# A fused Mamba and mixture kernel on eight cores: the deep memory scanned state by state, and the mixture's work at other steps

**Profiler page.** How to read it: one execution, slowest core, us unless ns; L and a number is a source line. 1 busy time by engine, 2 the same in 40 slices (tenths; PEclk the granted TensorE clock), 3 DMA queues, 4 the chain that set the end, 5 groups by cost and what they waited for, 6 DMA issues and landing times.

```text
span 118.7 us, 1128 instructions; the slowest of 8 cores (114.5 to 118.7 us)
## 1 busy us (share of the span) xinstructions
PE 97.9 (82%) x249; PEld 43.2 (36%) x249; DVE 95.9 (81%) x153; ACT 72.3 (61%) x177; POOL 70.1 (59%) x99
## 2 busy tenths in 40 slices
PE   3999999899999999989719993965880299999950
PEld 2445434246433233423213331411210237666450
DVE  0456957779999999999999939399999999994340
ACT  1206187999999576999101599999608999400000
POOL 4343986351299896449499999998004486652000
PEclk9999988888888888888885687588555558888887
DMA  3984000029996005999991009100000000000011
GB/s 87 189 235 137 1 0 2 13 55 88 238 196 177 1 3 61 111 120 176 175 250 57 0 27 103 47 0 0 0 0 0 3 0 3 6 0 0 0 46 56
DMA packets 6071, 7.90 MB, mean 67 GB/s; under 512 B 2092, under 2 KB 3587, under 8 KB 6060
## 3 DMA queue, kind: packets, MB, share of 16 engines
q1 hardware_dynamic: 5752, 7.39, 32.6%
q10 hardware_dynamic: 308, 0.39, 1.0%
HBM read 7.47 MB, written 0.31 MB: 66 GB/s over the span
## 4 chain that ended last, share of the span: by engine, by line
PE 37%; ACT 22%; DVE 21%; issue 15%; POOL 1%; DVEq 0%; POOLq 0%
PE y L1167 11%; ACT w_decay L720 7%; ACT ring L736 6%; DVE bu L966 6%; DVE ring L985 5%; PE bu L1083 4%; DVE w_decay L975 3%; PE bu L1041 3%; PE bu L1050 2%; DVE dt L1008 2%; PE post_bank L1178 2%; PE pre_bank L1178 2%; PE pre_bank L1199 1%; PE post_bank L1199 1%; DVE hid L991 1%
## 5 line engine op out<-in xcount | busy, mean ns | idle before, releaser
L661 POOL TENSOR_TENSOR hc<-ring,C_all 128x512 f32<-128x512 f32 x31 | 39.0, 1271 | 22.5 <-DVE ring L985 22.4
L985 DVE TENSOR_TENSOR_SCAN ring<-ring,w_decay,bu 128x512 f32<-128x512 f32 x32 | 39.6, 1263 | 4.0 <-ACT ring L736 2.1
L1167 PE MATMUL y<-hc,early_s 128*128 128x512 f32 x64 | 41.9, 766 | 0.0
L736 ACT ACTIVATE ring<-dt,early_s 128x512 f32<-128x512 f32 x32 | 20.7, 709 | 0.1
L966 DVE TENSOR_TENSOR bu<-dtu,spread 128x512 f32<-128x512 f32 x32 | 20.4, 683 | 0.0
L1056 PE MATMUL spread<-split_BC,pick 128*128 128x512 bf16 x16 | 6.9, 452 | 14.1 <-DVE bu L966 14.1
L1167 PEld LDWEIGHTS y<-hc,early_s 128*128 128x128 f32 x64 | 14.3, 237 | 11.5 <-issue 9.7
L729 ACT ACTIVATE w_input<-dt,early_s 128x76 f32<-128x76 f32 (+7 forms) x32 | 12.7, 398 | 4.6 <-DVE w_decay L975 4.6
L975 DVE TENSOR_TENSOR_SCAN w_decay<-w_decay,w_input 128x228 f32<-128x228 f32 (+3 forms) x8 | 11.4, 1469 | 0.1
L1056 PEld LDWEIGHTS spread<-split_BC,pick 128*128 128x128 bf16 x16 | 1.6, 103 | 24.3 <-DVE bu L966 22.3
L720 ACT ACTIVATE w_decay<-dt,early_s 128x56 f32<-128x56 f32 (+7 forms) x32 | 10.2, 400 | 0.0
(11 more groups left out here) (178 smaller groups left out, 148.1 us busy)
## 6 DMA issues: line engine op xcount, KB each, us to landing
C_all<-BC_rows SPq DMA_DIRECT2D x8, 512.0 KB, 12.2
late_s<-late SPq DMA_DIRECT2D x1, 704.0 KB
B_near<-BC_rows SPq DMA_DIRECT2D x1, 392.0 KB, 11.8
B_deep<-BC_rows SPq DMA_DIRECT2D x1, 300.0 KB, 5.1
x_tok<-x SPq DMA_DIRECT2D x1, 256.0 KB, 4.4
out<-x_tok SPq DMA_DIRECT2D x2, 128.0 KB, 2.7
B_near<-BC_rows SPq DMA_DIRECT2D x1, 224.0 KB, 7.2
early_s<-early ACTq DMA_DIRECT2D x1, 192.0 KB, 3.3
```

The lines of the kernel that those rows point to most:

```text
L661: pool.tensor_tensor(hc[:, k % HC_SLOTS, :], ring[:, k % RING, :], C_all[:, n % C_SLOTS, :], ALU.mult).then_inc(S["hc_done"], 1)
L736: act.activation(ring[:, k % RING, :], dt[:, h, OWN], ACT.Exp, scale=A[:, h * NS + s:h * NS + s + 1]).then_inc(S["dA_done"], 1)
L985: dve.tensor_tensor_scan(ring[:, k % RING, :], ring[:, k % RING, :], bu[h][:, :], enters, ALU.mult, ALU.add).then_inc(S["h_done"], 1)
L1167: pe.matmul(y[k % DC][:, :], ident, hc[:, k % HC_SLOTS, :], start=False, stop=False, skip_group_check=True).then_inc(S["hc_used"], 1)
```

**Starting point.**

| what | value |
|---|---|
| median of three runs | 119.61 us (119.46 to 119.81) |
| the profiled execution's own time | 120.71 us |
| its span, slowest core (all cores) | 118.7 us (114.5 to 118.7) |
| TensorE busy, and mean granted clock of the slowest core | 97.9 us, 82%; 0.779 |
| VectorE busy | 95.9 us, 81% |
| ScalarE busy | 72.3 us, 61% |
| GpSimd busy | 70.1 us, 59% |
| chain that ended last, by engine | PE 37%, ACT 22%, DVE 21%, issue 15% |

**Reference program.**

```python
xn = layernorm(x)                                   # x: [2, 2048, 128]
# Mamba branch, 256 channels, 16 states
dA = exp(dt_t[..., None] * A)
h  = dA * h + (dt_t * u_t)[..., None] * B_t[:, None, :]
y_t = einsum('bds,bs->bd', h, C_t)                  # then y = (y + u_c * D) * silu(z), out = y @ W_out.T
# mixture branch, 8 experts of 64 hidden units, the best 2 of them, and one shared expert
gate = normalised sigmoid scores of the best 2
h = gelu(xn @ W1 + b1); expert_out = sum_e gate_e * (h_e @ W2_e + b2_e)
shared = gelu(xn @ Ws1 + bs1) @ Ws2 + bs2
x = x + mamba(xn) + expert_out + shared
```

**Patch.** The tables put the mixture's work at other steps. VectorE scans the deep memory as ten short scans, each pair directly in front of the first step of its state. GpSimd multiplies the deep inputs at steps 15, 17, 19, 21 and 23. ScalarE's exponent sums no longer wait for the scans of the deep memory: their elementwise output, which nobody reads, goes for those states to buffers that are free by then. PE is TensorE, ACT ScalarE, DVE VectorE, POOL GpSimd in the names of the tables.

```diff
--- before.py
+++ after.py
@@ -105,10 +105,10 @@
-PE_AT = {'x_dbl': 2, 'dt0': 4, 'dt1': 4, 'ffn0': 7, 'ffn1': 8, 'ffn2': 12, 'ffn3': 12, 'shared': 12, 'gatesT': 16, 'gate0': 17, 'gate1': 18, 'gate2': 20, 'gate3': 20, 'experts': (23, 24, 26, 28), 'flag': 30}
-ACT_AT = {'window1': 5, 'logits': 4, 'silu': 5, 'x_dbl': 10, 'dt': 13, 'window2': 15, 'gelu': 17, 'gates': 18, 'window3': 19, 'gatesT': 20}
-DVE_AT = {'route': 5, 'dt': 13, 'asked': 29, 'gate': (21, 21, 22, 23)}
-POOL_AT = {'window1': 2, 'window2': 5, 'gating': 11, 'dt': 14, 'window3': (15, 16, 17, 18, 19)}
+PE_AT = {'x_dbl': 2, 'dt0': 4, 'dt1': 4, 'ffn0': 7, 'ffn1': 8, 'ffn2': 10, 'ffn3': 10, 'shared': 10, 'gatesT': 14, 'gate0': 15, 'gate1': 15, 'gate2': 18, 'gate3': 19, 'experts': (21, 21, 21, 21), 'flag': 30}
+ACT_AT = {'window1': 5, 'logits': 4, 'silu': 5, 'x_dbl': 10, 'dt': 13, 'window2': 15, 'gelu': 17, 'gates': 18, 'gatesT': 19, 'window3': 20}
+DVE_AT = {'route': 5, 'dt': 13, 'asked': 29, 'gate': (17, 18, 20, 21)}
+POOL_AT = {'window1': 2, 'window2': 5, 'gating': 11, 'dt': 14, 'window3': (15, 17, 19, 21, 23)}
 DEEP_ROWS_AT = 4
@@ -723,10 +723,19 @@
             def window_exponents():
-                act.wait_ge(S["w_scanned"], DC * len(GROUPS))
+                def spare(h, s):
+                    if s >= DEEP_STATES:
+                        return window(w_input, h, s)
+                    if s > 1:
+                        first = (WIN[2] + WIN[3] + WIN[4]) * h + sum(WIN[2:s])
+                        return e_rows_sb[:, :, :].rearrange("p c t -> p (c t)")[:, first:first + WIN[s]]
+                    return (soft, relu)[h][:, :, :].rearrange("p c t -> p (c t)")[:, WIN[0] * s:WIN[0] * s + WIN[s]]
+
+                act.wait_ge(S["deep_dt"], 1)
+                act.wait_ge(S["w_scanned"], DC * NEAR_GROUPS)
                 for h in range(DC):
                     for s in range(NS):
-                        act.activation(window(w_input, h, s), dt[:, h, OWN0 - WIN[s]:OWN0], ACT.Copy,
+                        act.activation(spare(h, s), dt[:, h, OWN0 - WIN[s]:OWN0], ACT.Copy,
                                        scale=A[:, h * NS + s:h * NS + s + 1], accum_out=exponent[:, h, s:s + 1]).then_inc(S["exponent_done"], 1)
             def decay(k):
@@ -967,6 +976,14 @@
+            def deep_scan(s):
+                n = GROUPS[DEEP].index(s)
+                for h in range(DC):
+                    dve.wait_ge(S["w_decay_done"], DC * DEEP + h + 1)
+                    dve.wait_ge(S["w_input_done"], W_INPUTS[NEAR_GROUPS - 1] + n + 1)
+                    at = window(w_decay, h, s)
+                    dve.tensor_tensor_scan(at, at, window(w_input, h, s), 0.0, ALU.mult, ALU.add).then_inc(S["w_scanned"], 1)
+
             def window_scan(g):
                 ahead, last = AT[GROUPS[g][0]], AT[GROUPS[g][-1]] + 1 + WIN[GROUPS[g][-1]]
                 for h in range(DC):
@@ -978,7 +995,7 @@
             def scan(k):
                 s, h = state_of(k)
                 g = [n for n, g in enumerate(GROUPS) if s in g][0]
-                dve.wait_ge(S["w_scanned"], DC * g + h + 1)
+                dve.wait_ge(S["w_scanned"], DC * (g + (GROUPS[DEEP].index(s) if g == DEEP else 0)) + h + 1)
                 dve.wait_ge(S["dA_done"], k + 1)
                 dve.wait_ge(S["bu_done"], k + 1)
                 enters = w_decay[:, h, AT[s] + WIN[s]:AT[s] + WIN[s] + 1]
@@ -997,8 +1014,10 @@
                 if k % DC == 0:
                     for h in range(DC):
                         input_term(k + h)
-                if k in first_of:
+                if k in first_of and first_of[k] != DEEP:
                     window_scan(first_of[k])
+                if k % DC == 0 and state_of(k)[0] in GROUPS[DEEP]:
+                    deep_scan(state_of(k)[0])
                 scan(k)
                 part = k - DVE_AT["route"]
                 if 0 <= part < ROUTE_PARTS:
```

**Estimate beforehand.** VectorE and TensorE were taken to limit in turn. VectorE's last scan ending 4.0 - 1.0 - 0.3 = 2.7 us earlier plus 3.0 us at the end gave 5.7, taken as 5.4 us: 114.2 us, range 112.7 to 116.3.

**Effect.** Slower: a run takes 2.9% more time than it did.

The changed kernel takes 123.18 us (median of four runs, 122.64 to 123.56) against 119.71 us in the same comparison: a ratio of 1.0288, 95% interval 1.0247 to 1.0328, that is 3.5 us slower.

The account below looks back on a forecast made before the run.

Parts of the forecast that it names:

- Step 1: VectorE's deep-memory scans: ten separate scans have the columns of the two long ones, plus 0.3 us for more starts.
- Step 2: VectorE before its last scan: both waits for ScalarE go, 4.0 us, less 1.0 us for a new gate-product wait.
- the waits of 1.91 and 2.08 us for decay factors: VectorE before the 18th and 20th steps' scans: both waits for ScalarE were to go, 4.0 us together.
- the new waits for gate products: VectorE: the first gate product stands right behind a state sum VectorE needs; 1.0 us charged for a new wait.
- Step 3: TensorE's end: one product (about 0.8 us) and one sum (about 1.2 us) replace 4.96 us, 3.0 us less.
- the backlog: TensorE's last sum ended 4.96 us behind VectorE's last scan; expert groups at step 21 were to let TensorE keep up.
- its strongest rival: TensorE runs bunched experts and last sums at the lower clock; time stays near 120.3 us; same 0.02, slower 0.03.

**Why the prediction was wrong.**

The prediction was 114.2 us, 5.4 us less than before; measured were 123.18 us against 119.71 us. It had three terms. The price of the scans failed, and the other two had part of the mechanism and a wrong size.

**The main cause.** The new places put GpSimd's product for the deep memory's state 0 across VectorE's scans of state 3, and leave TensorE so little to do in front of its last work that this runs at the lower clock. With that product moved two steps earlier (and state 1's one step) and three idle-filling matmuls added on TensorE, the same kernel took 119.16 us, 4.0 us less than the changed kernel, and 0.9965 of the kernel before (0.9925 to 1.0005). The move is worth 1.7 us (120.86 to 119.16 us, both with the matmuls), the matmuls 2.3 us (123.18 to 120.86 us; 2.0 us by the ratios).

**Step 1, "the ten separate scans have the columns of the two long ones, and I add 0.3 us for more starts".** This failed. It took equal columns for equal time and didn't ask what GpSimd does meanwhile. The scans took 9.88 us on core 5, against 7.11 us there before and 6.11 us on the core that gave the price. One pair of 160 columns had 3.55 us of them; it took 0.86 us with the scans split and every place as before, where the big product was over. The term of 0.3 us for more starts was too small too: in that kernel the ten scans took 7.20 us on core 5, 1.1 us over 6.11 us, part of which were short overlaps with products in two pairs. Both engines read two SBUF operands there, and the one that came later stood for the rest of the other's instruction. The Trainium skill says this on its page "SBUF — State Buffer", section "Who interferes with whom": a VectorE instruction with two SBUF inputs contends with a GpSimd instruction that reads SBUF; the port pair that they share is an exclusive lock, and the issue order decides who waits. The trace agrees: the pair of scans ended where a full wait, of the first for one product and of the second for the next, puts its end (90.71 us).

The kernel before had this hidden at the cost of at most one wait. Its two long scans ran back to back, GpSimd having nothing to multiply because no step was scanned meanwhile; five cores show 6.10 or 6.11 us, one 6.39 us, and two about 7.1 us, where a product was still running. The ten scans stand in five places between the steps, and in the changed kernel three of the five pairs (160, 208 and 312 columns) ran into a product. The row that was used as the scans' price, 6.11 us, held no collision.

**Step 2, the waits on VectorE.** This was half right. The hidden products did come earlier on TensorE, the last GELU ended at 62.68 us on core 5 instead of 66.77 us, and the waits of 1.91 and 2.08 us for decay factors were gone. But not every core had stood for both: cores 3 and 5 of the kernel before had only 2.1 us. And the new waits for gate products came to 0.95 + 1.06 = 2.01 us on core 5, where one of 1.0 us was charged. The prediction had 4.0 - 1.0 = 3.0 us won there. Over the eight cores these waits were 3.2 us in the mean before and 2.2 us after, 1.0 us won, and on core 5 0.1 us.

**Step 3, "TensorE keeps up at the end", 3.0 us less behind the last scan.** The mechanism was right for the backlog and wrong for what follows from it. TensorE did keep up: on core 5 it stood for 4.02 us before the 31st sum. But the sums were priced at about 1.2 us from a stretch in which TensorE had worked without a break. In the changed kernel the last two took 2.07 and 2.08 us on core 5, and the first three groups of output products 0.99 to 1.06 us instead of 0.61 to 0.71 us before. From the last scan to the end core 5 took 11.61 us instead of 9.30 us. On all cores the 31st sum took 2.07 or 2.08 us; the output products were slow on four. The mean over the cores from the last scan to the end was 11.10 us. Three matmuls that do nothing but fill the gap brought core 5's sums back to 1.13 us and the mean over the cores to 9.34 us. The page "TensorE: Matmul & The Clock Gate" of the Trainium skill, in its part on the clock gate, has TensorE at half its clock by default and at the full clock while its recent activity keeps it there; the granted clock of 0.50 after the gap and of 1.00 in the filled kernel agrees. The prediction had named the lower clock, for the bunched experts and the last sums, as its strongest rival, with 120.3 us; it gave a slower kernel 3 chances in 100 and an equal one 2. It was right on the last sums. On core 5 the expert groups ran at 1.05 or 1.06 us each, so the loss wasn't theirs.

Also, 4.96 us from the last scan to the end of TensorE's sums was read off core 0, whose clock was 0.779. Cores at 0.88 to 0.91 had 3.3 to 3.4 us in that place. With the added matmuls, six cores had 2.55 to 2.57 us there, so that at the full clock a kept-up TensorE was worth about 0.8 us and not 3.0 us.

**The account.** The four cores of the kernel before with a clock of 0.88 to 0.91 took, in the mean, 41.65 us from the start of the last near-window scan (339 columns) to the end of the last step's scan, and 9.50 us from there to the end. The six cores of the changed kernel with such a clock took 43.78 and 10.92 us. That is 2.1 us more up to the last scan and 1.4 us behind it, together about 3.5 us, as measured. With all eight cores of the changed kernel (43.86 and 11.10 us) it is 3.8 us.

**What stays open.** With all places of before and only the scans split, the kernel took 120.69 us, 1.0% over the kernel before, while its eight cores' two stretches sum to 51.53 us against 51.15 us on those four cores of before. These means show 0.4 us of about 1.1 us. The rest seems to lie on the slowest core, which sets the time: in the profiled execution this was one of two cores whose last work ran at the low clock, and it took 10.10 us behind its last scan where six others took 8.64 to 8.87 us. No run separates this. And why a gap of 3.27 us before the last sums cost the clock in one kernel (expert groups put back between the late steps, 122.96 us) and not in another (the deep products earlier as well, 120.38 us, same chip) isn't settled. Neither the experts' old places alone nor the earlier products alone kept the full clock for the last sum on any core; both together did on six of eight.

**What to carry to other kernels.**

Before a long instruction is cut into pieces that are spread over a pipeline, list for each new place what the other engines run there, and whether it collides; a block that stops its neighbour may owe its low price to that stop. Where TensorE's backlog at the end is taken away, price its last matmuls at the lower clock as well (here 2.08 us for 1.12 us), because they may now follow a gap, and try cheap work in that gap. And take a wait or a backlog from several cores before it goes into a sum, since the slowest core of one execution may show its worst case.

**What the runs showed of the hardware that was not expected.**

- A scan that reads two SBUF operands stands behind a running GpSimd product as a whole: pairs of 160 columns took 0.86 us without the big product and 3.55 us beside it. The two engines also took turns: after the first scan GpSimd's next product went in front of the second scan, in the changed kernel and again in the kernel with the product moved (1.99 us for a pair of 0.75 us). GpSimd stood too: that next product took 1.46 us instead of 1.27 us in the changed kernel.
- Added matmuls made the kernel faster: three of them, 2.74 us long in all, took 2.3 us off the time (2.0 us by the ratios).
- The same gap of 3.27 us on TensorE was followed by a sum of 2.07 us in one kernel and of 1.12 us in another.
